# Cross-attention with 16 heads: the third quad of heads moved from a VectorE shift to ScalarE's exponential with bias and sum

### What does this kernel compute?

```python
# x (64,128,128), ctx (64,77,128), group_prob (64,128,77), mask (64,128,77)
def xattn(query, ctx, group_prob, mask):            # 16 heads of 8 columns
    q, k, v = split(query @ wq + bq), split(ctx @ wk + bk), split(ctx @ wv + bv)
    logits = einsum('bhqd,bhkd->bhqk', q, k) / sqrt(8) + (1 - mask) * -1e9
    attn = softmax(logits, axis=-1) * group_prob
    return merge(einsum('bhqk,bhkd->bhqd', attn, v)) @ wo + bo
x = x + tanh(g_xattn) * xattn(layernorm(x), ctx, group_prob, mask)
x = x + tanh(g_ffn) * ffn(layernorm(x))             # 32 experts of 64, the top 4 of each token
```

### What does the change do?

Quad 2 is now treated like quads 0 and 1: its exponential is taken by ScalarE out of PSUM with bias and sum, head by head. Only quad 3 is shifted and summed by VectorE, and the in-place exponential covers only that quad. A semaphore for each quad's maximum and one for the end of quad 2 carry the new order.

```diff
-        lg_done, max_ready = sems("lg_done", QUADS), sems("max_ready", 3)
-        shifted, exp_done = sem("shifted"), sems("exp_done", 2)
+        lg_done, max_ready = sems("lg_done", QUADS), sems("max_ready", QUADS)
+        shifted, exp_done, exp_third = sem("shifted"), sems("exp_done", 2), sem("exp_third")
...
                     pe.wait_ge(kblk_ready, t + 1)
-                    after(pe, exp_done[0], t)
+                    after(pe, exp_third, t)
                     after(pe, shifted, t)
...
                     after(act, w_ready, t - 1)
+                    after(act, d_done, t - 1)
                     exponentials(0)
                     exponentials(1).then_inc(exp_done[0], 1)
+                    exponentials(2).then_inc(exp_third, 1)
                     act.wait_ge(shifted, t + 1)
-                    o = soft[:, p, HALF * KEYS:H * KEYS]
+                    o = soft[:, p, 3 * 4 * KEYS:H * KEYS]
                     act.activation(o, o, ACT.Exp).then_inc(exp_done[1], 1)
...
                     dve.wait_ge(exp_done[1], t)
-                    dve.tensor_reduce(sums[:, q, HALF:H], heads_of(soft[:, q, HALF * KEYS:H * KEYS]), AX.X, ALU.add).then_inc(sumb_ready, 1)
+                    dve.tensor_reduce(sums[:, q, 12:H], heads_of(soft[:, q, 12 * KEYS:H * KEYS]), AX.X, ALU.add).then_inc(sumb_ready, 1)
                     dve.wait_ge(sumb_ready, t)
-                    dve.wait_ge(exp_done[0], t)
+                    dve.wait_ge(exp_third, t)
...
-                    for r in range(2):
+                    for r in range(QUADS):
                         dve.wait_ge(lg_done[r], t + 1)
                         dve.tensor_reduce(negmax[:, p, 4 * r:4 * r + 4],
                                           heads_of(ps[:, bank_lg[r], 0:4 * KEYS]),
                                           AX.X, ALU.max, negate=True).then_inc(max_ready[r], 1)
...
-                    dve.wait_ge(max_ready[2], (t + 1) * 2)
+                    dve.wait_ge(max_ready[3], t + 1)
                     after(dve, w_ready, t - 1)
                     after(dve, d_done, t - 1)
-                    for r in range(2, 4):
-                        v = dve.tensor_tensor(heads_of(soft[:, p, 4 * r * KEYS:4 * (r + 1) * KEYS]),
-                                              heads_of(ps[:, bank_lg[r], 0:4 * KEYS]),
-                                              negmax[:, p, 4 * r:4 * r + 4, None].broadcast_to([P, 4, KEYS]), ALU.add)
-                    v.then_inc(shifted, 1)
+                    dve.tensor_tensor(heads_of(soft[:, p, 12 * KEYS:16 * KEYS]),
+                                      heads_of(ps[:, bank_lg[3], 0:4 * KEYS]),
+                                      negmax[:, p, 12:16, None].broadcast_to([P, 4, KEYS]), ALU.add).then_inc(shifted, 1)
```

More of the change, by code:

```diff
@@ L484, in select @@
                     pe.wait_ge(sel_split, 2)
-                    pe.wait_ge(shifted, B)
+                    pe.wait_ge(exp_third, B)
                 after(pe, gates_copied, i)
@@ L827, in step @@
                                           AX.X, ALU.max, negate=True).then_inc(max_ready[r], 1)
-                    for r in range(2, 4):
-                        dve.wait_ge(lg_done[r], t + 1)
-                        dve.tensor_reduce(negmax[:, p, 4 * r:4 * r + 4],
-                                          heads_of(ps[:, bank_lg[r], 0:4 * KEYS]),
-                                          AX.X, ALU.max, negate=True).then_inc(max_ready[2], 1)
                 if batch(t - 1):
```

### Where does the old version spend its time?

One profiled execution on the slowest core, in us unless ns is written; L12 is line 12 of the kernel. 1 busy time (PEld: TensorE's weight loads), 2 busy tenths in 40 slices (PEclk: granted clock), 3 DMA queues, 4 the chain that ended last, 5 costly groups with the idle time before them and its releaser, 6 DMA issues. The chain is left out here.

```text
span 834.1 us, 22611 instructions
## 1 busy us (share of the span) xinstructions
PE 747.4 (90%) x6008; PEld 437.7 (52%) x6008; DVE 652.7 (78%) x1615; ACT 535.2 (64%) x1875; POOL 570.4 (68%) x805
## 2 busy tenths in 40 slices
PE   5748999999889999999984899999999999999997
PEld 4535666666556666666652344444444444444443
DVE  3768999999899999999984766666666676666663
ACT  1556888888778888888872555555555555555543
POOL 0417777767567777767761677777877877777786
PEclk8858999999899999999997899999999999999999
DMA  4631212121112212121203598888888878888784
GB/s 141 207 105 37 64 51 64 51 64 51 48 46 57 64 51 64 51 64 51 64 19 83 133 210 203 200 194 193 189 192 190 192 187 214 203 195 196 189 198 116
DMA packets 71557, 102.03 MB, mean 122 GB/s; under 512 B 18016, under 2 KB 54240, under 8 KB 71008
## 3 DMA queue, kind: packets, MB, share of 16 engines
q1 hardware_dynamic: 70512, 95.74, 47.4%
q10 hardware_dynamic: 1008, 5.85, 1.9%
HBM read 96.31 MB, written 5.24 MB: 122 GB/s over the span
## 5 line engine op out<-in xcount | busy, mean ns | idle before, releaser
L1119 POOL TENSOR_TENSOR hid_lo<-hid,hid_hi 128x512 f16<-128x512 f32 x256 | 293.4, 1160 | 93.5 <-ACT hid_hi L676 80.1
L676 ACT CAST hid_hi<-hid 128x512 f16<-128x512 f32 x256 | 156.5, 616 | 179.9 <-DVE hid L961 177.5
L961 DVE SCALAR_TENSOR_TENSOR hid<-ps,gates_wide 128x512 f32<-128x512 f32 x256 | 174.5, 688 | 117.5 <-PE ps L517 80.7
L609 ACT ACTIVATE soft<-ps,negmax 128x77 f32<-128x77 f32 x512 | 158.3, 336 | 27.5 <-DVE negmax L825 27.3
L1071 POOL TENSOR_TENSOR wmain<-soft,prob_g 128x512 f32<-128x512 f32 x64 | 76.0, 1187 | 116.5 <-PE ps L416 102.4
L609 ACT ACTIVATION_READ_ACCUMULATOR soft<-ps,negmax 128x1 f32 x512 | 110.8, 216 | 0.0
L531 PE MATMUL ps<-hid_hi,values_hi 128*128 128x512 f16 x256 | 97.1, 379 | 1.4 <-POOL hid_lo L1119 1.4
L517 PE MATMUL ps<-x_hi,keys_lo 128*128 128x512 f16 x256 | 98.3, 384 | 0.0
L516 PE MATMUL ps<-x_lo,keys_hi 128*128 128x512 f16 x256 | 98.3, 384 | 0.0
L515 PE MATMUL ps<-x_hi,keys_hi 128*128 128x512 f16 x256 | 98.2, 383 | 0.0
L532 PE MATMUL ps<-hid_hi,values_lo 128*128 128x512 f16 x256 | 97.0, 379 | 0.0
(11 more groups left out here) (132 smaller groups left out, 1562.6 us busy)
## 6 DMA issues: line engine op xcount, KB each, us to landing
gates_wide<-gates_dram SPq DMA_DIRECT2D x256, 256.0 KB, 7.4
mask_in<-in_mask_BxSxS_ik SPq DMA_DIRECT2D x64, 128.0 KB, 2.1
ctxT<-in_ctx SPq DMA_DIRECT2D x64, 102.5 KB, 2.0
probT<-in_fsideT SPq DMA_DIRECT2D x64, 64.0 KB, 1.9
out<-keys_raw SPq DMA_DIRECT2D x16, 256.0 KB, 2.3
x_all<-in_x ACTq DMA_DIRECT2D x2, 1536.0 KB, 6.3
prob_g<-in_fside_BxSxS SPq DMA_DIRECT2D x64, 38.5 KB, 1.8
keys_raw<-in_L_ffn_keys ACTq DMA_DIRECT2D x1, 1024.0 KB, 4.9
```

What stands on the lines that cost most here:

```text
L609: v = act.activation(soft[:, p, h * KEYS:(h + 1) * KEYS], ps[:, bank_lg[r], (h - 4 * r) * KEYS:(h - 4 * r + 1) * KEYS], ACT.Exp, bias=negm ...
L676: act.copy(hid_hi[:, f % RING, :], hid[:, f % LAG, :]).then_inc(hhi_ready, 1)
L961: dve.scalar_tensor_tensor(hid[:, f % LAG, :], ps[:, bank_u[f % UP], :], 0.0, gates_wide[:, f, :], ALU.max, ALU.mult).then_inc(hid_ready, 1)
L1119: pool.tensor_tensor(hid_lo[:, f % RING, :], hid[:, f % LAG, :], hid_hi[:, f % RING, :], ALU.subtract).then_inc(hlo_ready, 1)
```

### What were the times without the change?

| what | before |
|---|---|
| time, median of 3 runs (lowest to highest) | 839.85 us (839.15 to 841.05) |
| the profiled execution's own time | 835.94 us |
| its span | 834.1 us |
| PE busy over the span | 747.4 us (90%) |
| DVE (VectorE) busy | 652.7 us (78%) |
| ACT (ScalarE) busy | 535.2 us (64%) |
| POOL (GpSimd) busy | 570.4 us (68%) |
| L609 ACT exponential from PSUM, 128x77, 512 times | 158.3 us, 336 ns each |
| L609 ACT read of the accumulator, 512 times | 110.8 us, 216 ns each |
| L844 DVE shift, 128x308, 128 times | 54.6 us, 467 ns each |
| L809 DVE row sums, 128x616, 64 times | 50.0 us, 781 ns each |

### Faster or slower?

Change in run time: +0.87%.

| | before | after |
|---|---|---|
| time, median of 15 runs each (lowest to highest) | 839.40 us (835.66 to 841.90) | 846.18 us (842.67 to 851.59) |
| ratio to before | | 1.0087, 95% interval 1.0068 to 1.0107 |
| the profiled execution's own time, its span | 835.94, 834.1 us | 847.81, 845.6 us |

The kernel became slower by 0.9%. The head of the page after and its busy line show the trade: ScalarE (ACT) went from 535.2 to 588.2 us, VectorE (DVE) from 652.7 to 619.0.

What follows compares the result with a forecast made beforehand. The bound was to move from VectorE to ScalarE: qT ending at 5.12 us, a 0.1 us hand-over and 0.79 to the next exponential gave about 6.01 against 5.95, 4 us more over some 60 batches: 844 us, range 836 to 853.

Steps and rivals of the forecast that it cites:

- the bound moves from VectorE to ScalarE: Attention stage: VectorE was busy 59.30 of 60 us, ScalarE 50.55; after the change ScalarE was to set the period, about 6.01 us.
- VectorE's gain lies beside the new loop: Attention stage: one shift and half the row sum leave VectorE, an estimated 0.7 us a batch, without shortening the loop.
- VectorE for the bound before: Attention stage before the change: VectorE, busy 59.30 of 60 us, was taken as the bound.
- ScalarE's chain from the first exponential of a batch to the end of qT: Twelve exponentials 3.67 us, in-place one 0.37, copy 0.58 less 0.1 overlap, 0.24 from kT to qT; qT starts 4.76, ends 5.12.
- From the residual add to the next exponential: On VectorE, the row maxima follow the residual add and lead to the next exponential in 0.79 us.
- the hand-over from the end of qT to the residual add: From ScalarE to VectorE: 0.1 us assumed, so the residual add starts at 5.22 us, against 5.16 before.
- the 5.95 us of one batch: Attention stage before: one batch, 257.18 - 251.23 us, taken as the period to compare with 6.01.
- The multiplication by 60 batches: Attention stage: the period's rise from 5.95 to about 6.01 us, over some 60 batches, gives 4 us more.
- The way to the other side: Early maxima let ScalarE run back to back, 5.85 us a batch, ending 6 us sooner at 834; faster by over 0.2%: 0.21.

### Why the prediction held, and the term that was mis-sized

The main cause of the slowdown: with a third quad of exponentials, ScalarE reaches qT (the scaled queries that it copies out of PSUM) later; VectorE's residual add, which shares a PSUM bank with qT, now waits for it, and the row maxima and the next exponentials stand behind that add. The loop takes 6.10 us a batch, where the kernel before took 5.97 to 6.00. With kT and qT alone (the copies of the projected keys and queries) moved ahead of another copy on ScalarE, and no work taken away, the changed kernel fell from a ratio of 1.0087 to one of 0.9886 to the kernel before (825.09 us beside 835.34) and the period to 5.80; the same move in the kernel before changed nothing that can be measured (ratio 0.9989, 0.9966 to 1.0012). The prediction was 844 us, slower, in a range of 836 to 853; the time is 846.18 against 839.40 us.

- It said that the bound moves from VectorE to ScalarE and that VectorE's gain lies beside the new loop. Shown: with VectorE's old work put back into the changed kernel the time stayed at 845.54 us (ratio to before 1.0119, 1.0075 to 1.0164; the change itself 1.0087, 1.0068 to 1.0107). The new bound is a loop over both engines, not a full ScalarE: ScalarE still stands idle for some 0.26 us a batch ahead of the exponentials.
- It took VectorE for the bound before, as it is busy 59.30 of 60 us. That its relief pays where ScalarE has room is shown: with quad 2's softmax left out, so that VectorE is relieved and ScalarE not loaded, the kernel took 819.35 against 836.6 us. That VectorE was full with work is not: its normalization xn is recorded for 0.95 us where it waits for GpSimd's product and for 0.34 where it does not, and by the trace before the 5.95 us were a round through TensorE's transposes, GpSimd's product, VectorE's row sum and the residual add. Only the halved row sum lies on that round, not the shift that is saved; no run took the two apart.
- It added up ScalarE's chain from the first exponential of a batch to the end of qT as 5.12 us; in the trace after it takes 5.11 (first exponential at 254.43, qT at 259.09 for 0.45). That close agreement is in part luck: qT starts 4.66 us after the first exponential where 4.76 was forecast, and is recorded for 0.45 us where the 0.36 of the kernel before was taken. From the residual add to the next exponential it took 0.79 us; the trace has 260.53 - 259.73 = 0.80.
- The term that was mis-sized is the hand-over from the end of qT to the residual add: 0.1 us was assumed, without a row for it, and 259.73 - 259.54 = 0.19 us was measured. With the chain's two misses cancelling, that is the difference between the 6.01 us forecast and the 6.10 found.
- It took the 5.95 us of one batch for the period before; the means are 6.00 and 5.97. Against these, 6.01 us would have been only 1.4 us more over the 50 steady batches. So the size of the forecast, 4 us where 6.8 was measured, is in part luck too: the low base made the rise larger, the short hand-over made it smaller.
- The multiplication by 60 batches took every batch as a steady one. The last four, where ScalarE also begins the feed-forward stage, took 26.46 us in the changed kernel and 23.36 before; the three other profiled kernels whose ScalarE computes all its exponentials had 24.5 to 25.5 there, the other two 22.9 and 23.0, so some 1 to 3 us belong to it. Why they differ was not tried.
- The way to the other side that it named, ScalarE running back to back at 5.85 us a batch, is real but was not reached by the change: it took the reorder of kT and qT, and then 5.80 us was measured.

One expectation set for these runs failed. Taking the first quad's maximum ahead of the residual add was to free the exponentials; it made the kernel 857 us instead, because the add then came later and TensorE's transposes waited for it. By the trace that closes a loop through TensorE with a period of 6.28 us in most batches; no further run tested it.

### What carries over to other kernels?

Ahead of moving work to an engine with idle time, follow what stands behind the moved work on that engine: here ScalarE's 0.9 us of idle a batch (0.48 and 0.42) did not absorb its 0.83 us of added busy time (53.0 us over 64 batches), because an instruction that VectorE waited for stood behind it. A reorder on the loaded engine, the instruction that others wait for first, gave more (2.0% of the time before) than the change had cost (0.9%). An instruction that ends one wait can begin another: look at who waits for whatever is pushed back.

### What did the runs show of the hardware?

The recorded length of an instruction on ScalarE depends on how long the engine has been running without a pause. In the changed kernel the 128x77 exponentials lie between 315 and 389 ns, growing along each run of twelve, while from the second on they start every 0.30 us; qT takes 0.36 us before and 0.45 after. So chains there are better added up by starts than by lengths.

VectorE's normalization xn takes 0.33 to 0.34 us where GpSimd runs nothing (in the changed kernel at 20.59, 46.18 and 223.29 us). In the steady batches of both kernels it starts 0.3 to 0.8 us into GpSimd's product wmain, takes 0.48 to 0.96 us, and ends 0.07 to 0.09 us behind the product whatever its start. Two batches of the changed kernel:

```profile
207.50 1.18 POOL L1066 TENSOR_TENSOR wmain<-soft,prob_g 128x512 f32<-128x512 f32 x1 [1.64 <-PE ps L416]
...
208.00 0.77 DVE L807 TENSOR_SCALAR xn<-x_all,mean,rstd 128x128 f32 x1
...
257.46 1.19 POOL L1066 TENSOR_TENSOR wmain<-soft,prob_g 128x512 f32<-128x512 f32 x1 [1.76 <-PE ps L416]
...
257.78 0.96 DVE L807 TENSOR_SCALAR xn<-x_all,mean,rstd 128x128 f32 x1
```

The products end at 208.68 and 258.65, xn at 208.77 and 258.74. So part of VectorE's busy time, before as well, is waiting, some 0.6 us a batch where xn takes 0.95. The Trainium skill, in "SBUF — State Buffer", section "Who interferes with whom", says that VectorE in one of its two-port modes, which a tensor_scalar such as xn can enter, contends with GpSimd for the port pair that they share, and that whichever issues first keeps the pair for its whole instruction while the other is blocked. The trace agrees: xn ends 0.09 us behind the product from a start 0.50 or 0.32 us into it. No run here took the product away to prove it.
